# Expert rows accumulated into the residual by the fetching DMAs, with eight residual buffers in place of four

### Which function is being tuned?

```python
gate_scores = x @ Wg + bg
_, idx = jax.lax.top_k(gate_scores, K)                 # K = 2
mask = jax.nn.one_hot(idx, E, dtype=x.dtype).sum(axis=-2)
h = jax.nn.gelu(jnp.einsum('td,edh->teh', xf, W1) + b1[None], approximate=False)
y = jnp.einsum('teh,ehd->ted', h, W2) + b2[None]
out = jnp.einsum('ted,te->td', y, mf)                  # sum of the two chosen experts' rows
...
x = x + ffn(layernorm(x))                              # residual + both rows
```

### What does the change do?

The four plain fetches of a pair become four accumulating ones: each indirect DMA adds its rows to the residual buffer itself, which has to be loaded before. The two adds on VectorE are gone, and with them the eight buffers for expert rows; the residual buffers become eight, carved from the three regions. The second expert's two fetches of a pair stand 16 slots (two pairs) behind the first expert's, and wait until those have landed. The store stands 22 slots behind the first fetches and waits for all four of them. The residual load stands 13 slots ahead of the first fetches (before: 1 behind), and GpSimd lets the first load go (`started`) when both windows of the last aggregation step are summed.

```diff
@@ -38,7 +38,7 @@
 EXPERTS_AT = [42, 64, 83, 101, 116]
 STREAMED_TO = 108
 MOVES_FROM, MOVE_SLOTS, COMBINED_FIRST = 104, 8, 13
-BUFFERS = 4
+BUFFERS = 8
 DRAIN = 40
 ROWS16 = 112
 PART_TILES = [24, 22, 20, 18, 16]
@@ -1936,16 +1936,16 @@
 
 
 
+    BEHIND = 2
+
     def __init__(self, k, gate, experts, out):
         self.k, self.gate, self.experts, self.out = k, gate, experts, out
         self.x_in, self.fetched, self.stored = ([k.sem(f"combine_{n}{b}") for b in range(BUFFERS)] for n in (
             "x_in", "fetched", "stored"))
-        self.summed, self.done, self.started = (k.sem("combine_" + n) for n in ("summed", "done", "started"))
-        rows = lambda take: take(2 * k.C)[0:P].rearrange("p (b c) -> p b c", c=k.C)
+        self.started = k.sem("combine_started")
         takes = [k.carve(hot[:, :, :].rearrange("p a b -> p (a b)")) for hot in k.onehot]
-        self.ya, self.yb = ([rows(takes[b * 2 // BUFFERS]) for b in range(BUFFERS)] for _ in range(2))
-        take = k.carve(k.rows_flat[:, 0:k.EPT * k.F])
-        self.x2 = [rows(take) for _ in range(BUFFERS)]
+        takes.append(k.carve(k.rows_flat[:, 0:k.EPT * k.F]))
+        self.x2 = [takes[b * 3 // BUFFERS](2 * k.C)[0:P].rearrange("p (b c) -> p b c", c=k.C) for b in range(BUFFERS)]
         pairs = [(part, first + i) for part, (first, tiles) in enumerate(k.parts) for i in range(0, tiles, 2)]
         self.pairs, self.todo = len(pairs), {}
         scattered = k.parts[-1][1] // 2
@@ -1957,19 +1957,20 @@
             at = max(at, stored[part])
             self.todo[at] = (m, part, tile)
             at += MOVE_SLOTS
-        assert max(self.todo) + 20 < (k.NS + DRAIN) * k.EPT
-
-    def due(self, n, e, after):
-        return self.todo.get(n * self.k.EPT + e - after, (None, None, None))
+        self.second_at = {at + self.BEHIND * MOVE_SLOTS: what for at, what in self.todo.items()}
+        assert max(self.second_at) + 20 < (k.NS + DRAIN) * k.EPT
+
+    def due(self, at, n, e, after):
+        return at.get(n * self.k.EPT + e - after, (None, None, None))
 
     def sp(self, sp, n, par, r, e):
         k = self.k
-        m, part, tile = self.due(n, e, 14)
+        m, part, tile = self.due(self.second_at, n, e, 6)
         if m is not None:
-            sp.wait_ge(self.done, m + 1)
             b = m % BUFFERS
+            sp.wait_ge(self.fetched[b], m // BUFFERS * 64 + 64)
             move_rows(sp, k.pair_rows(self.out, tile), self.x2[b], self.stored[b])
-        m, part, tile = self.due(n, e, 1)
+        m, part, tile = self.due(self.todo, n, e, -13)
         if m is not None:
             b = m % BUFFERS
             if m >= BUFFERS:
@@ -1984,37 +1985,31 @@
         for b in range(BUFFERS):
             sp.wait_ge(self.stored[b], 32 * len(range(b, self.pairs, BUFFERS)))
 
+    def add(self, m, part, tile, c):
+        k = self.k
+        for h in range(2):
+            k.nc.gpsimd.indirect_dma_start(
+                self.x2[m % BUFFERS][:, h, :], None, k.d_ys[part],
+                bass.IndirectOffsetOnAxis(ap=k.slots[:, c, tile + h:tile + h + 1], axis=0),
+                compute_op=ALU.add).then_inc(self.fetched[m % BUFFERS], 16)
+
     def pool(self, pool, n, e, summed):
-        k, nc = self.k, self.k.nc
-        m, part, tile = self.due(n, e, 0)
-        if m is None:
-            return
-        b = m % BUFFERS
-        if m == 0:
-            pool.wait_ge(summed, k.NS * 2 + 2)
+        k = self.k
+        if (n, e) == self.start_at():
+            pool.wait_ge(summed, k.NS * 2 + 4)
             pool.sem_inc(self.started, 1)
-        if m == BUFFERS // 2:
-            pool.wait_ge(summed, k.NS * 2 + 4)
-        if m >= BUFFERS:
-            pool.wait_ge(self.done, m + 1 - BUFFERS)
-        self.experts.wait_part(pool, part)
-        for h in range(2):
-            for c, y in enumerate((self.ya, self.yb)):
-                nc.gpsimd.indirect_dma_start(
-                    y[b][:, h, :], None, k.d_ys[part],
-                    bass.IndirectOffsetOnAxis(ap=k.slots[:, c, tile + h:tile + h + 1], axis=0)).then_inc(self.fetched[b], 16)
-
-    def dve(self, dve, n, par, r, e):
-        k, nc = self.k, self.k.nc
-        m, part, tile = self.due(n, e, 12)
-        if m is None:
-            return
-        b = m % BUFFERS
-        dve.wait_ge(self.fetched[b], m // BUFFERS * 64 + 64)
-        nc.vector.tensor_tensor(self.ya[b], self.ya[b], self.yb[b], ALU.add).then_inc(self.summed, 1)
-        dve.wait_ge(self.x_in[b], m // BUFFERS * 32 + 32)
-        dve.wait_ge(self.summed, m + 1)
-        nc.vector.tensor_tensor(self.x2[b], self.x2[b], self.ya[b], ALU.add).then_inc(self.done, 1)
+        m, part, tile = self.due(self.second_at, n, e, 0)
+        if m is not None:
+            pool.wait_ge(self.fetched[m % BUFFERS], m // BUFFERS * 64 + 32)
+            self.add(m, part, tile, 1)
+        m, part, tile = self.due(self.todo, n, e, 0)
+        if m is not None:
+            pool.wait_ge(self.x_in[m % BUFFERS], m // BUFFERS * 32 + 32)
+            self.experts.wait_part(pool, part)
+            self.add(m, part, tile, 0)
+
+    def start_at(self):
+        return divmod(MOVES_FROM * self.k.EPT, self.k.EPT)
 
 
 def run_layer(nc, t, out):
```

### Where does the old version spend its time?

The page is one execution under the profiler, slowest core; times in us unless marked ns, Lnnn a source line. Parts: engine busy times, 40 slices in busy tenths (PEclk is TensorE's granted clock), DMA queues, the critical chain, the costliest instruction groups (busy, mean ns, idle before and its releaser), DMA issues.

```text
span 5234.9 us, 67269 instructions
## 1 busy us (share of the span) xinstructions
PE 3710.1 (71%) x20512; PEld 3203.6 (61%) x20512; DVE 1861.4 (36%) x5406; ACT 1458.9 (28%) x3646; POOL 3746.0 (72%) x4146
## 2 busy tenths in 40 slices
PE   5767887666666676666577764488768868877894
PEld 4646776555555555555456543378658767766784
DVE  7542222444444444443344422122212312311443
ACT  2251111222222222222222200044324423423331
POOL 2137777777777777777777777777777777777677
PEclk8858888666666666666676655589869878977997
DMA  3153333333333333332333323366646655655886
GB/s 91 46 152 101 106 104 93 84 90 85 91 87 88 87 89 87 88 87 75 111 87 94 85 73 90 95 184 189 187 114 193 192 152 172 197 164 159 222 217 181
DMA packets 490701, 639.86 MB, mean 122 GB/s; under 512 B 130760, under 2 KB 400431, under 8 KB 489999
## 3 DMA queue, kind: packets, MB, share of 16 engines
q1 hardware_dynamic: 332684, 365.92, 23.5%
q0 software_dynamic: 157696, 269.98, 20.2%
HBM read 470.37 MB, written 164.69 MB: 121 GB/s over the span
## 4 chain that ended last, share of the span: by engine, by line
POOL 34%; issue 11%; PE 4%; DMA 2%; DVE 0%; ACT 0%; SPq 0%; DVEq 0%; POOLq 0%; ACTq 0%
POOL gathered_rows L708 28%; POOL expert_in_rows L1719 4%; POOL onehot L2003 2%; PE bank L1852 2%; PE bank L1837 2%; DMA onehot<-expert_out_rows,slots 0%; DMA gathered_rows<-g_table,idx 0%; DMA work<-xm_rows 0%; DMA expert_in_rows<-work,slots 0%; SPq L86 0%; PE bank L727 0%; ACT aggT L1890 0%; DMA expert_out_rows<-aggT 0%; PE bank L1870 0%; ACT L1890 0%
## 5 line engine op out<-in xcount | busy, mean ns | idle before, releaser
L708 POOL DMA_INDIRECT gathered_rows<-g_table,idx x3328 | 3157.3, 949 | 1024.0 <-issue 1012.4
L727 PE MATMUL bank<-onehot,gathered_rows 128*128 128x80 f32 x6656 | 1586.1, 348 | 1199.9 <-DMA gathered_rows<-g_table,idx 1186.7
L727 PEld LDWEIGHTS bank<-onehot,gathered_rows 128*128 128x128 f32 x6656 | 1278.6, 246 | 1561.5 <-DMA gathered_rows<-g_table,idx 1008.7
L771 DVE TENSOR_TENSOR aggT<-aggT,bank 128x80 f32 x416 | 99.1, 238 | 1232.4 <-PE bank L727 1223.5
L1837 PE MATMUL bank<-nodes,aggT 128*125 x1920 | 481.9, 396 | 12.1 <-ACT aggT L1890 6.9
L1837 PEld LDWEIGHTS bank<-nodes,aggT 128*125 128x125 f32 x1920 | 357.8, 197 | 62.0 <-issue 15.9
L1890 ACT ACTIVATE aggT<-bank,work 128x125 f32<-128x125 f32 x960 | 271.0, 368 | 357.3 <-PE bank L1852 296.0
L2003 POOL DMA_INDIRECT onehot<-expert_out_rows,slots x200 | 253.6, 1268 | 82.9 <-issue 56.0
L748 DVE TENSOR_TENSOR onehot<-bank,dstT 128x1280 f32<-128x1280 f32 x208 | 308.5, 1483 | 0.1
L1852 PE MATMUL bank<-work,nodes 128*128 128x125 f32 x1920 | 278.4, 306 | 30.7 <-ACT aggT L1890 30.7
L1852 PE MATMUL bank<-work,aggT 128*128 128x125 f32 x1920 | 279.7, 307 | 28.4 <-ACT aggT L1890 27.9
(11 more groups left out here) (190 smaller groups left out, 4797.7 us busy)
## 6 DMA issues: line engine op xcount, KB each, us to landing
gathered_rows<-g_table,idx POOLq DMA_INDIRECT x3328, 2.5
aggT<-in_ffn_W SPq DMA_DIRECT2D x97, 512.0 KB
nodes<-in_ffn_W SPq DMA_DIRECT2D x88, 512.0 KB
expert_in_rows<-zeros SPq DMA_DIRECT2D x120, 250.0 KB
work<-expert_in_rows SPq DMA_DIRECT2D x120, 224.0 KB
expert_out_rows<-aggT SPq DMA_DIRECT2D x120, 224.0 KB
xnT_tiles<-gathered_rows SPq DMA_DIRECT2D x100, 125.0 KB, 2.1
more<-xnT_tiles SPq DMA_DIRECT2D x100, 125.0 KB
```

The costliest lines, as they stand in the source:

```text
L708: nc.gpsimd.indirect_dma_start(self.rows[:, k, :], None, table, bass.IndirectOffsetOnAxis(ap=idx[par][:, e:e + 1], axis=0)).then_inc(got[k ...
L727: mm = nc.tensor.matmul(window[w][:, 0:SPAN], self.rows[:, k, :], onehot[par][:, e, :], start=(e % WIN == 0), stop=(e % WIN == WIN - 1))
```

### What were the times without the change?

| | before |
|---|---|
| device time, median of 3 (lowest to highest) | 5245.34 us (5243.2 to 5246.44) |
| profiled execution, its own time / its span | 5236.66 us / 5234.9 us |
| PE busy | 3710.1 us (71%) |
| GpSimd (POOL) busy | 3746.0 us (72%) |
| VectorE (DVE) busy | 1861.4 us (36%) |
| combine fetches (line 2003), 200 | 253.6 us, mean 1268 ns, 82.9 us idle before them |
| last edge gather issued / first combine fetch | 4825.40 us / 4826.65 us |

### Faster or slower?

The kernel now needs 2.7% more time.

| | before | after |
|---|---|---|
| device time, median (lowest to highest) | 5245.89 us (5243.2 to 5246.69) | 5388.69 us (5385.57 to 5392.73) |
| ratio, 95% interval | | 1.0274 (1.0256 to 1.0291) |
| span of the profiled execution | 5234.9 us | 5383.8 us |
| GpSimd busy | 3746.0 us | 3904.5 us (+158.5) |
| packets of DMA queue 0 / bytes | 157,696 / 269.98 MB | 215,296 / 270.20 MB |

The kernel is 142.8 us slower. The last two rows split the 148.9 us between the profiled spans at the point where the earlier trace rows stood. Some 6 us of these lie ahead of the combines: the last edge gather was issued at 4831.42 us in place of 4825.40.

A forecast was written before the change was run, and what follows sets the result against it. The prediction took GpSimd's fetches and PE's experts as equally tight after 4825 us. From 5245 us it added 3 (end), 4 (start) and 5 (accumulating) to reach 5257 us, range 5224 to 5312.

The forecast's parts named there:

- What bounds the kernel: After the last edge gather at 4825 us, GpSimd's fetches and PE's experts are equally tight, meeting at the fifth part's 5.56 us wait.
- Removed waits: In the combines, GpSimd's 18 us of buffer waits and VectorE's 103.4 us of fetch waits go, most of the 18 off the path.
- the late start: At the combines' start, GpSimd idles some 13 us for last gather, sums and residual load; +0 to 10 us, +4 entered.
- The named way to a faster kernel: VectorE hands PE operands sooner, fifth part ready some 15 us earlier, accumulation free: 5230 us; chance of faster 0.28.
- The tail: At the end, two fetches slip behind the fifth part's wait (+3 us), last pair waits about 1, final adds go (-1): +3 us.
- the price of accumulating: In the combine fetches, a cost no row priced: 0.1 us more GpSimd time for each of 200, +5 us entered as likeliest.
- how much reaches the end: Of 20 us added to GpSimd over 200 combine fetches, perhaps 10 us were to reach the kernel's end.
- The rival mechanism, full DMA engines: While the experts run, a second read per row could push DMA engines, at 0.83, near full; no separate size or chance.

### Why was the prediction wrong?

**The main cause of the measured outcome.** An accumulating fetch holds GpSimd 1.99 us, a plain one 1.20 us (medians); the 200 together took 405.5 us in place of 253.6, on an engine that issues almost back to back from the last edge gather to the end. With the accumulation alone taken out of the changed kernel the time was 5238.5 us (ratio 0.9996); with plain fetches and GpSimd made about equally slow by clearing memory, 5371.24 us against 5378.74 us for the change beside it; with accumulation alone put into the kernel before, 5377.62 us. 142.8 us was lost.

**What bounds the kernel: right.** The prediction said that GpSimd and PE are co-critical after 4825 us, and that the fifth part's fetches wait for the last expert rows. In the trace before, that wait of 5.56 us is put down to an add on VectorE; with plain fetches in the changed kernel, which has no such add, it is still there, 6.88 us, at the same moment, and put down to the expert rows' store.

**Removed waits worth little: not contradicted.** The buffer waits (18 us) and VectorE's 103.4 us of waiting were said to lie mostly off the path. With all of them gone, the new order in and the fetches plain, the time moved by -2.6 us, within its interval. That is a balance with the late start; what the waits were worth alone, no run shows. The named way to a faster kernel, VectorE handing PE its operands some 15 us sooner, did not open: PE ended its last expert step 4.6 us earlier (5163.97 against 5168.62 us), but the last store of expert rows left SyncE only 0.6 us earlier (5171.87 against 5172.46 us).

**The late start: right in kind, too large at the end.** Some 13 us of idle GpSimd were foreseen, and 7.68 + 6.20 us came with plain fetches. Of it +4 us was to reach the end. The fifth part's first fetch moved by 0.4 us: the 18 us of buffer waits that were gone and 8.6 us less in the fetches themselves made up for it.

**The tail: right in its parts, over-counted in the sum.** Two fetches more behind the last wait and some 1 us of waiting on the last pair were foreseen, less the two adds: +3 us. With plain fetches the last fetch stood 49.9 us behind the fifth part's first one in place of 47.6, with a wait of 0.84 us in it, and the stretch behind it was 8.0 us in place of 9.7: +0.6 us.

**The step that failed: the price of accumulating.** The prediction called it unpriced and entered +5 us, from a guess of 0.1 us more GpSimd time per fetch. It is 0.79 us, eight times that, and the term came to some 145 us (142.8 + 2.6). All terms but this one came to +7 us, and were measured at -2.6 us.

**A second miss in the same step: how much reaches the end.** The prediction let half of GpSimd's added time (10 of 20 us) reach the end, because the experts bound the last part. But such room is a number of microseconds, and not a share: before, GpSimd waited 5.56 us for the fifth part's rows. From plain to accumulating fetches in the changed kernel, the fetches' time rose by 160.5 us (245.0 to 405.5); GpSimd's idle time after 4826 us fell only from 116.5 to 100.7 us, and the profiled span grew by 147.9 us. With half the fetches accumulating, 67.9 of 79 us arrived.

**PE starved too, but that is not the loss.** SyncE stores a pair only when its fetches have landed, and its next expert load stands behind that store. So PE's waits for expert input rose from 6.5 to 79.9 us, and the last store of expert rows left SyncE 118 us later (5290.50 against 5172.46 us). Yet PE was through with the experts 15 us before GpSimd was through with the fetches ahead of the fifth part (5274.66 against 5289.65 us), and GpSimd then waited 8.17 us, hardly more than before. With plain fetches and GpSimd slowed by clearing, it did not wait there at all beyond its pause of 0.18 us, and 132.6 us were lost; with accumulation alone put into the kernel before, PE waited 21.3 us for its input, and 136.6 us were lost.

**The rival mechanism, full DMA engines, was named and is not the main cause.** Their time in the fetches' queue did nearly double, from 132 to 249 us. But the run with plain fetches and a slowed GpSimd had a DMA share of 0.53 in a stretch where the changed kernel had 0.87, and its PE was starved as much; with plain fetches alone the share was 0.87 as well, and PE was busy 39.3 of 40 us. Beside GpSimd's time, the accumulation may cost up to some 17 of the 140 us of its own (an estimate: 7.5 us between the changed kernel and the slowed one, whose GpSimd was held 9.8 us longer). How, stays open; its fetches landed 7.9 us after their issue in place of 4.4.

Two pages bear on the price. The Trainium skill, "Collectives: The Full Stack", section "The bandwidth ceiling: the fold count and why AG ≠ RS ≠ AR", says that a ReduceScatter, in which the DMA engines add, is slower because the add "needs **two source reads**", with a read descriptor for each source, not because the adding takes cycles. By that a fetch should load the DMA engines more for the same bytes; the traces agree, 288 packets more per fetch and 249 against 132 us in queue 0. The Trainium skill, "DMA: Bandwidth & Descriptors", section "SWDGE vs HWDGE vs iDMA", says that for DMAs issued from GpSimd a program on GpSimd's own cores computes the descriptors. That the added 0.79 us is the making of more descriptors would fit both; the runs show the time and the packets, not what GpSimd does in it.

### What carries over to other kernels?

An accumulating DMA from GpSimd is not the plain one with a free add: time one of each before a plan rests on it, above all where GpSimd's issue is back to back. Here 200 x 0.79 us of a critical engine were paid for 100 VectorE adds whose removal, together with the new order, gained nothing measurable. Before you say that another engine's chain will hide a delay, read how long the wait is in which it could hide (here 5.56 us), and follow the in-order queue that feeds that engine: a wait on the delayed engine may stand ahead of its loads and stores. And before you blame an engine that starves, look whether it is through before the one that bounds the end.

### What did the runs show of the hardware?

- An indirect fetch of 125 rows of 1 KB held GpSimd 1.20 us in the median (1.18 to 1.85 us, mean 1.27 us in the kernel before), the same fetch accumulating 1.99 us (1.98 to 2.59 us, mean 2.03 us); the idle 0.30 us between two fetches stayed.
- In the new order, without VectorE's adds of the pairs, the mean of a plain fetch was 1.23 us in place of 1.27 us.
- An accumulating fetch made 288 DMA packets more for the same bytes (57,600 for 200; 28,800 for 100), and landed 7.7 us after its issue in the median, 5.7 to 12.7 us; plain in the same order, 5.2 us, 3.8 to 8.6 us.
- Clearing 128 x 800 and 128 x 940 floats held GpSimd 0.78 and 0.90 us in the last stretch (0.84 and 0.94 us in the mean over all 200), and the pause before the next fetch was 0.18 us in place of 0.30 us, so a filler has to be sized by the period it gives and not by its own duration.
